# Two-layer attention and expert kernel: a square root on ScalarE for the last pair of each layer, paced weight loads, and another order at the ends of attention and in the last sums

## The edit

1. `load_rest`: four loads of 2 MB, issued one behind the other at the start, become 32 loads of one expert's 256 KB each, two for every step of layer 0's attention: one waits for the step's maxima, one for its exponentials. The small weights of layer 1 are loaded after step 8; the zero rows are stored before the weights.
2. The last pair of each layer: `deviations(LAST)` on GpSimd (add, power, product, negation) is gone. ScalarE takes a square root (`rooted`), with table loads for Sqrt and back to Exp in its tail; VectorE takes the reciprocal and normalises. `PRIOR` is normalised on ScalarE instead of VectorE.
3. Ends of attention: the fourth-last pair is ranked and placed a step earlier, its scatters and those of the pair ahead of it move up; `PRIOR` gets its logits and its choice inside the last step instead of in the tail, its ranks before the last values.
4. Border between the layers: sequence 0 of layer 1 has its deviations alone, before the statistics of sequence 1; five more `unread` matmuls before it.
5. Last sums: seven groups, the first and last of one sequence each, instead of six; for sequences 8 to 15 VectorE makes every residual sum, GpSimd none. Eight banks instead of seven get the residual ahead of the expert rows, behind 12 `unread` matmuls instead of 14.

```diff
-L_GROUPS = ((0, 2), (2, 5), (5, 8), (8, 11), (11, 14), (14, 16))
+L_GROUPS = ((0, 1), (1, 3), (3, 6), (6, 9), (9, 12), (12, 15), (15, 16))
...
         def chosen(s):
-            if s.c >= B:
-                return THIRD if s.c == B else None
+            if s.c > B:
+                return None
+            if s.c >= B - 2:
+                return s.back(5) if live_pair(s.back(5)) else None
             return s.back(6) if live_pair(s.back(6)) else None
         def placed(s):
-            if s.c > B:
-                return THIRD
+            if s.c >= B - 1:
+                return s.back(6) if live_pair(s.back(6)) else None
             return s.back(7) if live_pair(s.back(7)) else None
...
             def load_rest():
-                load(wa1[:, :].rearrange("p (e f) -> p e f", e=E), a["L0_ffn_w1"].rearrange("e d f -> d e f"), "wa1")
-                load(wa2[:, :]..., "wa2")
-                ...  (LATE, then wb1 and wb2)
+                pieces = ([lambda e=e: load(wa1[:, e * F:(e + 1) * F], w1_[e], "wa1") for e in range(E)]
+                          + [lambda e=e: load(blocks(wa2, e), w2_[e], "wa2") for e in range(E)]
+                          + [lambda e=e: load(blocks(wb1, e), w3_[e], "wb1") for e in range(E)]
+                          + [lambda e=e: load(wb2[:, e * F:(e + 1) * F], w4_[e], "wb2") for e in range(E)])
+                for c in range(B):
+                    layers[0]["mx"].wait(sp, Step(c))
+                    pieces[2 * c]()
+                    layers[0]["ex"].wait(sp, Step(c))
+                    pieces[2 * c + 1]()
+                    if c == B // 2:
+                        late_rows()
-            load_rest()
             hear(sp, "rows")
             for e in range(E):
                 sp.dma_start(xg_dram[e * REGION:e * REGION + P, :], zero_row[:, :]).then_inc(s_zero, 16)
+            load_rest()
...
# GpSimd, attention
-                    if live_pair(b4):
+                    if live_pair(b4) and live(s):
                         deviations(b4)
-                    if s.c == B:
-                        placed_rows(FOURTH.back(2))
-                        scatter(FOURTH.back(2), 1)
-                    if s.c == B + 1:
-                        scatter(FOURTH, 1)
...
+                        if l == 1 and s.c == 0:
+                            S["ln1"].wait(pool, s)
+                            pool.tensor_scalar(eps_[:, 0:1], mv[:, 0, 1:2], EPS, None, ALU.add).then_inc(s_alone, 1)
+                            ... (power, product, negation of sequence 0)
...
+                    if s.c == B - 1:
+                        scatter(FOURTH.back(2), 1)
                     if s.c == B:
                         placed_rows(FOURTH)
                         scatter(FOURTH, 0)
+                        scatter(FOURTH, 1, (0,))
+                        deviations(PRIOR)
+                        scatter(FOURTH, 1, (1,))
                     if s.c == B + 1:
                         placed_rows(THIRD)
                         scatter(THIRD, 0)
+                        scatter(THIRD, 1)
                 def tail():
-                    scatter(THIRD, 1)
-                    deviations(LAST)
                     counted(PRIOR)
...
# GpSimd, last sums
-                if b % 2:
+                if b % 2 and b < B // 2:
                     pool.tensor_tensor(res[:, b, :], nrm[:, b, :], x[:, b * D:(b + 1) * D], ALU.add).then_inc(l_odd, 1)
...
# TensorE, attention
+                    if s.c == B + 1:
+                        S["f4"].wait(pe, THIRD, 1)
+                        turn_rows(PRIOR, bank[7])
...
+                    if s.c == B + 1:
+                        logits(PRIOR, bank[7])
...
                 def tail():
                     weighted(LAST)
                     weights(LAST)
+                    ranks(PRIOR, Step(B - 1))
                     values(LAST, bank[5])
-                    logits(PRIOR, bank[7])
                     project(LAST)
...
-                    ranks(PRIOR, Step(B - 1))
                     turn_rows(LAST, bank[6])
                     logits(LAST, bank[6])
...
-                    unread(bank[0][:, :], 30)
+                    unread(bank[0][:, :], 35)
...
# ScalarE, attention
+                def rooted(b):
+                    S["f1"].wait(act, b)
+                    act.activation(frs[:, :, 0], fmv[:, :, 1], ACT.Sqrt, bias=eps_col[:, 0:1]).then_inc(S["rs2"].sem, 1)
...
                 def tail():
+                    act.activation(preload[:, 3 + l:4 + l], zero_row[:, 0:1], ACT.Sqrt)
                     if l == 0:
-                        masked(1, 0, range(G), bank[3])
+                        hear(act, "consts")
+                        masked(1, 0, (0, 1), bank[3], done=False)
+                        rooted(LAST)
+                        masked(1, 0, (2, 3), bank[3], first=False)
+                        act.activation(preload[:, 5 + l:6 + l], zero_row[:, 0:1], ACT.Exp)
                     else:
-                        for g in range(4):
+                        turn(0)
+                        rooted(LAST)
+                        for g in range(1, 4):
                             turn(g)
+                        act.activation(preload[:, 5 + l:6 + l], zero_row[:, 0:1], ACT.Exp)
                     S["t2"].wait(act, LAST)
                     copied(LAST, bank[6])
...
# VectorE, attention and last sums
                 def normalised(b):
-                    S["rs2"].wait(dve, b, 2)
+                    S["rs2"].wait(dve, b, 1)
+                    dve.reciprocal(frs[:, :, 1], frs[:, :, 0]).then_inc(S["rs2"].sem, 3)
+                    S["rs2"].wait(dve, b)
...
                 def tail():
                     divided(LAST, bank[5])
-                    S["lg"].wait(dve, PRIOR)
-                    read_logits(PRIOR, bank[7])
+                    read_ranks(PRIOR)
+                    place(PRIOR)
                     residual(LAST)
                     row_stats(LAST)
-                    choose(PRIOR)
                     normalised(LAST)
-                    read_ranks(PRIOR)
-                    place(PRIOR)
...
-                    if b % 2 == 0:
+                    if b % 2 == 0 or b >= B // 2:
                         add(b)
```

More of the change, by code:

```diff
@@ L242, in build @@
         first_row = sb("first_row", [P, NT])
-        preload = sb("preload", [P, 3])
+        preload = sb("preload", [P, 7])
         eps_col = sb("eps_col", [P, 1])
@@ L317, in build @@
         s_scaled, s_first = sem("s_scaled"), sem("s_first")
+        s_alone = sem("s_alone")
         l_row = [sem(f"l_row{g}") for g in range(len(L_LOADS))]
@@ L436, in load_rest, with late_rows @@
             def load_rest():
-                load(wa1[:, :].rearrange("p (e f) -> p e f", e=E), a["L0_ffn_w1"].rearrange("e d f -> d e f"), "wa1")
[L438 to L445, removed]
+                w1_, w2_ = a["L0_ffn_w1"], a["L0_ffn_w2"].rearrange("e (c p) d -> e p c d", p=P)
+                w3_, w4_ = a["L1_ffn_W1"].rearrange("e (c p) d -> e p c d", p=P), a["L1_ffn_W2"]
+                blocks = lambda w, e: w[:, e * F:(e + 1) * F].rearrange("p (c d) -> p c d", c=FC)
+                pieces = ([lambda e=e: load(wa1[:, e * F:(e + 1) * F], w1_[e], "wa1") for e in range(E)]
+                          + [lambda e=e: load(blocks(wa2, e), w2_[e], "wa2") for e in range(E)]
+                          + [lambda e=e: load(blocks(wb1, e), w3_[e], "wb1") for e in range(E)]
+                          + [lambda e=e: load(wb2[:, e * F:(e + 1) * F], w4_[e], "wb2") for e in range(E)])
+                def late_rows():
+                    with nc.allow_non_contiguous_dma(reason="two biases of 128 numbers, reordered"):
+                        for dst, src in LATE:
+                            load(dst, src, "w1")
+                for c in range(B):
[5 more added lines that the diff above has]
+                        late_rows()
             def attention():
@@ L496, in _ @@
             for b in range(0, B, 2):
-                sp.wait_ge(l_add, b // 2 + 1)
-                sp.wait_ge(l_odd, b // 2 + 1)
+                sp.wait_ge(l_add, b // 2 + 1 if b < B // 2 else b + 2 - B // 4)
+                sp.wait_ge(l_odd, min(b // 2 + 1, B // 4))
                 sp.dma_start(out[b:b + 2].rearrange("b p d -> p b d"), res[:, b:b + 2, :]).then_inc(l_store, 16)
@@ L630, in step @@
                         eps_, r_, q_, nq = (rstd[:, k, :] for k in range(4))
-                        two = mv[:, s.slot(UN):s.slot(UN) + 2, :]
+                        S["xn"].wait(pool, s.back(1))
+                        if l == 1 and s.c == 0:
+                            S["ln1"].wait(pool, s)
+                            pool.tensor_scalar(eps_[:, 0:1], mv[:, 0, 1:2], EPS, None, ALU.add).then_inc(s_alone, 1)
+                            pool.wait_ge(s_alone, 1)
+                            pool.tensor_tensor(r_[:, 0:1], eps_[:, 0:1], mhalf[:, 0:1], ALU.pow).then_inc(s_alone, 1)
+                            pool.wait_ge(s_alone, 2)
```

(83 more changed lines are left out.)

## What the kernel has to compute

```
x = x + tanh(g_xattn[0]) * L0_xattn(layernorm(x), ctx)
x = x + tanh(g_ffn[0])   * L0_ffn(layernorm(x))        # softmax gate, top 2 of 8, gelu
x = x + tanh(g_xattn[1]) * L1_xattn(layernorm(x), ctx) # with biases
x = x + tanh(g_ffn[1])   * L1_ffn(layernorm(x))        # top 2 of 8, relu
# L1_ffn ends in a layer norm: layer_norm(tgt + tgt2) * gamma + beta
# layernorm(x) = (x - mean) / sqrt(var + 1e-5)
```

## Baseline

| | |
|---|---|
| median of 3 runs | 455.82 us (455.46 to 455.91) |
| profiled execution | 457.92 us, span 455.9 us |
| busy: PE / DVE / ACT / POOL | 402.4 / 313.4 / 228.4 / 238.6 us |
| weight loads of 2048 KB: issue to landing | 9.9 and 17.2 us (medians of two groups) |

### Profiler output for the unedited kernel

One profiled execution on the slowest core, in us unless ns is written; L12 is line 12 of the kernel. 1 busy time (PEld: TensorE's weight loads), 2 busy tenths in 40 slices (PEclk: granted clock), 3 DMA queues, 4 the chain that ended last, 5 costly groups with the idle time before them and its releaser, 6 DMA issues. The chain is left out here.

```text
span 455.9 us, 15994 instructions
## 1 busy us (share of the span) xinstructions
PE 402.4 (88%) x5477; PEld 327.1 (72%) x5481; DVE 313.4 (69%) x1128; ACT 228.4 (50%) x653; POOL 238.6 (52%) x411
## 2 busy tenths in 40 slices
PE   7898999997699799999789999998597999999881
PEld 4565676675449799999356666666476999999681
DVE  4765899987477666665747789888563675666454
ACT  3643555553724244444045666664353666666433
POOL 7311246666724345545122337765776878844436
PEclk9797999999699899999959999999977999999986
DMA  7969000111122122221300001001211222222163
GB/s 193 323 170 277 3 16 28 28 41 32 47 56 56 51 70 74 75 70 48 95 19 25 26 27 39 27 27 34 91 44 45 62 69 67 74 74 67 32 191 86
DMA packets 38691, 32.75 MB, mean 72 GB/s; under 512 B 6984, under 2 KB 32245, under 8 KB 38613
## 3 DMA queue, kind: packets, MB, share of 16 engines
q1 hardware_dynamic: 34069, 22.12, 17.9%
q0 software_dynamic: 4544, 9.61, 6.7%
HBM read 20.50 MB, written 11.21 MB: 70 GB/s over the span
## 5 line engine op out<-in xcount | busy, mean ns | idle before, releaser
L674 POOL DMA_INDIRECT o_rows<-room,ids x78 | 78.2, 1002 | 73.1 <-DVE room L1638 48.8
L717 PE MATMUL banks<-room 128*128 128x128 f32 x624 | 86.0, 282 | 4.2 <-DVE room L1615 2.5
L717 PE MATMUL banks<-wa,room 128*128 x624 | 84.5, 279 | 0.1
L717 PEld LDWEIGHTS banks<-room 128*128 128x128 f32 x624 | 78.4, 197 | 6.5 <-issue 6.3
L586 POOL DMA_INDIRECT xg_rows<-xfa,slots x64 | 64.1, 1001 | 28.0 <-issue 19.0
L717 PEld LDWEIGHTS banks<-wa,room 128*128 128x128 f32 x624 | 77.7, 196 | 0.4 <-issue 0.2
L1144 ACT ACTIVATE room<-banks 128x384 f32<-128x384 f32 x128 | 52.4, 495 | 18.0 <-PE banks L717 17.6
L1396 DVE TENSOR_REDUCE mx<-banks 128x8 f32<-128x648 f32 x64 | 50.2, 825 | 14.8 <-PE banks L717 14.2
L1250 ACT ACTIVATE room<-banks,b_cols 128x128 f32<-128x128 f32 x156 | 44.7, 368 | 28.0 <-PE banks L717 26.6
L1615 DVE COPY room<-wa 128x512 f32 x78 | 34.2, 440 | 28.6 <-issue 18.9
L1099 ACT ACTIVATE room<-banks 128x128 f32<-128x128 f32 (+1 forms) x110 | 30.8, 280 | 27.0 <-PE banks L720 27.0
(11 more groups left out here) (202 smaller groups left out, 687.1 us busy)
## 6 DMA issues: line engine op xcount, KB each, us to landing
room<-xg_rows SPq DMA_DIRECT2D x78, 68.5 KB
wa<-in_L_ffn_w SPq DMA_DIRECT2D x1, 2048.0 KB, 9.9
wb<-in_L_ffn_W SPq DMA_DIRECT2D x1, 2048.0 KB, 17.2
ob<-o_rows SPq DMA_DIRECT2D x32, 64.0 KB, 1.9
wb<-o_rows SPq DMA_DIRECT2D x6, 256.0 KB, 4.5
o_rows<-room,ids POOLq DMA_INDIRECT x78
x<-in_x SPq DMA_DIRECT2D x4, 256.0 KB, 3.3
xg_rows<-xfa,slots POOLq DMA_INDIRECT x64, 2.5
```

The lines of the kernel that those rows point to most:

```text
L674: pool.indirect_dma_start(out=o_dram[l], in_=o_sb[t.slot(UN)][:, :], in_offset=None, out_offset=bass.IndirectOffsetOnAxis(ap=ids[t.slot(UN ...
L717: return pe.matmul(out_, lhsT, rhs, start=start, stop=stop)
```

## Timing with the edit

Run time went down by 2.3%.

| | before | changed |
|---|---|---|
| median of 10 runs | 455.64 us (450.91 to 461.52) | 444.00 us (441.84 to 445.93) |
| ratio | 1 | 0.9773, 95% interval 0.9736 to 0.9810 |
| profiled execution, span | 457.92 us, 455.9 us | 449.7 us, 447.4 us |

By the ratio the change takes 10.3 us off (8.7 to 12.0). The ratio compares means of fast runs, without the slow ones (461.52 us before, 449.0 to 449.7 us changed), so it gives 10.3 us where the medians differ by 11.6. The profiled execution of the changed kernel is longer than all of its ten timed runs, and that of the kernel before (457.92 us) is 2.3 us above that kernel's median.

What follows compares the result with a forecast made beforehand. Five stretches change, each with its own bound: 4.5 + 2.8 + 1.4 + 1.5 + 1.2 = 11.4 us, so 444.4, put at 445.2 us since part is usually given back; range 440.5 to 450.5.

Steps and rivals of the forecast that it cites:

- Start: Layer 0's attention: paced loads remove TensorE's 1.7 us issue stall and most of the slow stretch behind: 4.5 us.
- Ends of attention: End of each layer's attention: GpSimd's last scatters end sooner, by 2.8 us in layer 1, 1.4 in layer 0.
- Border: Between the layers: TensorE's 3.11 us gap shrinks to about half a microsecond; 3 us if clock stays up, 1.5 counted.
- Last sums: End of the kernel: GpSimd loses four sums of 0.45 us, VectorE takes them and nearly becomes the bound: 1.2 us.
- The way to a slower end: Layer 0's steps: the 32 pieces cause eight issue stalls of 1.68 us, 13.4 us, about 462 us; slower 0.05.

## Looking back

### Why the forecast of 445 us held, though its largest term was too big

The kernel went from 455.64 to 444.00 us, 10.3 us by the ratio of 0.9773. No single part carries it. The main cause is the ends of attention, by their new order: 2.7 us in the stretches there, and perhaps 1.1 us more from the clock in the experts behind; with the change at these ends alone the kernel gained 3.2 us (1.3 to 5.2). The border, the last sums and the paced loads measured about 2 us each in the traces. The forecast had five terms, with a sum of 11.4.

**Start, forecast 4.5 us: the step that failed.** It said that the 2 MB loads stall TensorE once for 1.68 us on issue, that the clock then falls to its lower level, and that pacing saves both. The mechanism is right: with the burst put off to the sixth step of attention the stall moved there (1.95 and 2.07 us, at 322 and 360 GB/s) and the kernel took 5.5 us more, and none of the three traces with paced loads has such a wait there. The size is not: the forecast took one execution for the typical one. Five traces with whole loads at the start have waits of 1.68, 1.57, 0.28, 0.53 + 0.31 and 1.41 + 1.96 us, and the clock fell behind them in three of the five. With the paced loads alone the kernel gained 2.0 us (0.3 to 3.8).

The traces show two opposite parts in it, measured at the reciprocals of layer 0's softmax sums, one a step of attention. From the third to the 12th the five with whole loads take 50.9 to 57.9 us, 53.6 in the mean, the three paced ones 49.9 to 50.5, 50.2 in the mean: 3.4 us for pacing. But the third reciprocal comes at 34.9 to 35.3 us with whole loads and at 36.1, 36.2 and 38.2 us with paced ones: 1.8 us against it, with the clock at its lower level for about 13.7 us there in all three, for 6.9 us or less in the five. Whether pacing causes this is open; with the burst put off, and so with no weight load in flight either, it came at 33.0 us. Together, the 12th is reached at 88.7 us in the mean with whole loads, at 87.0 with paced ones: 1.6 us. Even that hangs on which executions were traced: without the two traces of the executions of 457.9 and 453.1 us (whole loads) and that of 449.7 us (paced), all long for their kernels, the means are 86.9 (three) and 87.5 us (two).

In every trace the clock falls to its lower level for some microseconds between 11 and 33 us, with or without loads in flight, which pacing does not mend. The Trainium skill, "TensorE: Matmul & The Clock Gate", Part 1, says that the moment of a change of the clock varies from run to run; by it a slow stretch of one trace should not be priced whole, and the trace agrees: three kernels with the same code up to there (paced loads alone, the changed kernel, the changed kernel with the last pair's root on GpSimd) have the low clock from 12.5, 11.4 and 19.4 us on.

**Ends of attention, forecast 2.8 and 1.4 us.** It said that GpSimd's scatters end last, that the load of the Exp table holds the copy of the last pair's rows, and that GpSimd arrives earlier. All three are in the trace: the rows are turned at 325.86 in layer 1 and copied at 327.33, behind a table load of 1.28 us; GpSimd arrives so early that it then waits 2.25 us for the last row numbers. The Trainium skill, "ScalarE: Activation LUTs", What ACT_TABLE_LOAD costs, has 1283 ns for such a load, which the trace agrees with, and another 1380 ns of draining; from the start of the load to that copy it is 1.40 us here, the warm-up activation included, so the draining isn't seen. The stretches from the reciprocal of the last sequence to the first tile load became shorter by 2.9 us in layer 1 (20.24 to 17.35) and 1.1 in layer 0 (20.51 to 19.42). What the forecast did not see is the price: the fourth-last pair's choice now stands ahead of the maxima of the next sequence on VectorE, and that step takes 1.1 us more in each layer. Counted from ahead of it, over three traces with the new form and five with the old, the gain is 2.4 us in layer 1 and 0.3 in layer 0; the last step gives 0.5 back in each. The gain is the order's, not the root's: with the last pair's root back on GpSimd and the new order kept, these two stretches are 18.61 us in layer 0 and 18.25 in layer 1, 0.1 us together above the changed kernel's. The root on ScalarE gives 0.9 us in layer 1 and costs 0.8 in layer 0. That kernel as a whole took 446.37 us, a ratio of 0.9834 (0.9762 to 0.9905), which overlaps with the changed kernel's; whether the root is worth something beyond these stretches is open.

**Not forecast: the clock at the start of layer 1's experts.** Before, TensorE idled 1.86 us for the first tile and then ran at its lower clock for some 7 us. With the new ends and the root on ScalarE the gap is 0.63 us or less and the clock stays at 1.00; these three traces take 87.6 us for the experts in the mean, the five with old ends 88.7: 1.1 us. The size is weak: the kernel with the root on GpSimd had the low clock too (0.65 and 0.78 in the two windows of 6 us there) and took 87.75 us.

**Border, forecast 1.5 us.** It said that the gap of 3.11 us closes and that later gaps may still bring the clock down. So it was: with the border alone the clock fell about 4 us later, counted from the first load of expert rows, where TensorE waited 1.69 us for the first maxima. The stretch from that load to layer 1's first reciprocal is 18.3 us in the mean of four traces, 20.5 in five: 2.1 us, of which 0.5 is lost again on the way to the 12th reciprocal, mostly in one trace. The gap was not the whole of it: only two of the five traces with the old border have it, and the other three took about as long. In the changed kernel's own profile only 0.2 us is left of the gain, as the first of the unread matmuls ran at the lower clock there (a wait of 1.16 us on issue stood ahead of them) and the last held back the first sequence by 2.4 us. With the border alone the whole time showed nothing (0.8 lost to 2.3 gained).

**Last sums, forecast 1.2 us.** Right in kind: 23.8 us became 21.9, 1.9 us. VectorE took the sums without turning into a worse bound; how much of it the smaller last group gave was not measured by itself. The time of the kernel with this part alone can't tell it from nothing.

**The way to a slower end** was that pieces of 256 KB would stall issue as the burst did, eight times. It did not happen: while these loads go out, to 110 us, the three paced traces have waits on issue of at most 0.35 us behind 28 us, at 85 to 92 us, and two kernels with whole loads wait 0.31 us at matmuls of the same line there.

The terms from the traces: 1.6 + 0.3 + 2.1 - 0.5 + 2.4 + 1.1 + 1.9 = 8.9 us, less some 0.8 us by which layer 0's experts were slower in the traces with new ends, which is not explained. That is 8.1 where the ratio has 8.7 to 12.0. So the total held in part by luck: terms that were too small (border, sums, the clock at the experts, which had none) made up for the start. How much of the 10.3 us is the pacing's stays open between about 2 and 4 us: taking it out of the changed kernel cost 3.6 us, with overlapping intervals.

### What to carry to other kernels

A stall seen once in a trace is a draw, not a price: look for it in several executions before it goes into a sum, above all where the clock of TensorE multiplies it. When work is moved up to relieve a tail, look at what it now stands ahead of in the step that takes it: here 1.0 us of VectorE's work met 0.4 us of slack, and gave back a third of the tail's gain. Large weight loads that nobody waits for yet are better spread over the steps here, since a full set of DMA queues also held up an engine that waited for no data at all.

### What the runs showed of the hardware that was not expected

- While whole loads kept the queues at 270 to 360 GB/s, TensorE stood up to 2.07 us on nothing but issue; one wait, of 1.57 us, came some 2 us after the burst, at 8 GB/s. Loads of 256 KB, two a step at about 100 GB/s, left no wait over 0.35 us.
- A wait on issue can come without a burst: at the end of layer 0's experts TensorE waited 0.55 to 1.43 us on issue in six of the nine traces; in the three that were measured for it (paced loads alone, changed kernel, new ends alone) the queues moved 44 to 49 GB/s there.
- Both kinds are waits for instructions, as far as the traces tell. The page lists DMA queue 8 under instructions, and each trace has 46 packets of 16 KB on it. The nine traces have 13 waits on issue of 0.5 us or more in layer 0's attention and at the end of its experts. Of these 12 end 1.3 to 1.5 us after such a packet is through; the 13th, the one at 8 GB/s, ends 2.1 us after. No run changed this queue, so the cause is read from times, not shown by an experiment. The queue's line in the page of the changed kernel, with packets, MB and the share of the DMA engines:

```profile
q8 instruction: 46, 0.75, 0.7%
```

- The same idle gap does different things to the clock. At the start of layer 1's experts it stayed up after 0.63 us or less, in three traces, and fell after 0.96 to 2.67 us, in six. At the border a wait of 1.69 to 1.73 us for the first maxima went with a fall in six traces of seven; in the kernel with the root on GpSimd it was 1.69 us too, and the clock stayed at 1.00.
- Equal code spread by 10.6 us over ten runs of the kernel before (450.91 to 461.52) and by 7.9 us over all fourteen executions of the changed one (441.84 to 449.7).
